# Two graph layers on one Trainium2 core: the edge gathers cut into chunks of 128 edges in place of 125

## The chip, the cores and the metric

The kernel runs on one core of a Trainium2 chip (trn2). The metric is the device time of one execution in microseconds (us). The profile is of one execution, and its engines are PE (TensorE matmul) with PEld (its weight loads), DVE (VectorE), ACT (ScalarE), POOL (GpSimd) and SP (SyncE, which only issues DMAs). Data moves on 16 DMA engines that all queues share.

## The reference

3125 nodes with 256 features pass through two layers. In each layer a graph aggregation is added to a dense path. The list of 53125 edges (25000 random pairs in both directions and one self-loop per node) is sorted by its target.

```python
# layer 0
msgs = edge_vals[:, None] * X[edge_src]                   # X = layernorm(x)
H = jax.ops.segment_sum(msgs, edge_dst, num_segments=N)
H = relu(jnp.dot(H, W) + b)
x = x + H + linear_attention(xn)                          # 4 heads, softmax over keys
x = x + moe(layernorm(x))                                 # 8 experts, all computed, top 2 weighted
# layer 1
proj = node_features @ w3.T + b3
agg = jax.ops.segment_sum(proj[edge_index[0]], edge_index[1], num_segments=n)
x = x + node_features @ w1.T + agg @ w2.T + attention_block(xn)
x = x + slice_attention(layernorm(x))
```

## The kernel before

Nodes are worked on in 25 tiles of 125. Layer 0 has a stage that makes keys and queries (the K stage), two short ones (context, fold), and a stage with the eight experts (the M stage), which also does the residual sums, the next normalisation and the table for layer 1. Layer 1 has a query stage, context and fold, a stage that does the rest of both sub-blocks tile by tile (the E stage), and a short end that writes the output.

The aggregation lies under those stages. The edges are cut into 425 chunks of 125, and five chunks make a group, 85 groups in all (`NCH`, `GK`, `NG`, lines 18 to 20). For each chunk POOL issues one indirect DMA (`fill`, line 655), which reads 125 rows of 1 KB out of a table in HBM by the index column `src_i[:, c]`. DVE builds for each chunk a 125 x 96 matrix that has the edge's weight (in layer 0) or one at the target's offset in a window of 96 nodes (`one_hots`, lines 1526 and 1529). PE multiplies the gathered rows by it, both halves of the features, and sums the five chunks in one bank (`group`, line 749). DVE adds the bank to the accumulator `HT` at the group's base node (`add`, line 1540). `next_and` is the one-hots of the following group and then the sum of this one.

The place of each group in the program is written out. `need(t)` is the number of groups that must be done before tile t can be read, and `M_CUM` and `E_CUM` spread the groups over the tiles of the M stage and the E stage. In the M stage a tile has eight slots, one for each expert, and `M_AT` says in which slots a group stands: (1, 3, 6) for three groups, (1, 3, 5, 6) for four. In the E stage a tile has two or three groups. POOL follows the same plan and runs ahead by three groups in the M stage and by two in the E stage. Between its gathers POOL also does the inverse square roots that each tile's normalisations wait for: lines 690 (`rt`), 641 (`st`) and 698 (`LN`). Its queue is in order, so such an operation stands behind the gathers that are ahead of it. In layer 0 the gathered rows go into a ring of 24 buffers (`KQ`), in layer 1 into one of 10 (`big`). A gather into a used buffer waits until PE has consumed it.

At the start SP issues three loads of the edge list (targets, sources, weights; line 545 by the helper `load`), each to 85 partitions of 625 values, one partition for each group. Behind them on the same queue are the ten loads of x: five blocks, each of 112 and of 13 partitions. DVE first does the statistics of block 0, then the index work on the edge list (`indices`, lines 1590 to 1604), then block 1, the tables that PE has transposed (`tables`, line 1612) and the other blocks. ACT normalises the tiles (line 1249), SP stores them to the table (line 559), and POOL's gathers start after that. `x_left` counts edges that do not fall into their group's window; a catch-up loop (`left_out`) runs if there are any.

Of the kernel before, what the change touches and what calls it, by code (L numbers as in the profile page):

```python
# [6 lines left out]
I32 = mybir.dt.int32  # L7
ALU = mybir.AluOpType
# [8 lines left out]
E = 53125  # L17
NCH = E // TK
GK = 5
NG = NCH // GK  # L20
W = 96
# [12 lines left out]

STEP = 36.75
BACK = 41.5
# [58 lines left out]
def build(nc, x, src, dst, edge_weight, W0g, b0g, wqkv, mem_kv, wout0, bout0, gout0, gpre, router, we1, be1,  # L95
# [15 lines left out]
    with ExitStack() as ctx:  # L111
# [12 lines left out]
        stg = sb("stg", [128, 2562])  # L124
        onehot = sb("onehot", [TK, 2, GK, W])
        src_i = sb("src_i", [TK, NCH], I32)
        dst_r = sb("dst_r", [TK, NCH])
        w_e = sb("w_e", [TK, NCH])
        tq = sb("tq", [TK, 2 * D])
        idx = sb("idx", [TK, 2, GK], I32)  # L130
        base = sb("base", [1, NG], I32)
        x_low, x_left, x_one = sb("x_low", [NG, 1]), sb("x_left", [NG, 1]), sb("x_one", [NG, 1])
        x_cnt = sb("x_cnt", [1, 1], I32)
        x_d = sb("x_d", [TK, GK])
        x_lowi = sb("x_lowi", [NG, 1], I32)
        iota = sb("iota", [TK, W])
        ident = sb("ident", [128, 128])
# [38 lines left out]
        def part(buf, at, shape):  # L176
# [7 lines left out]
            if len(shape) == 4:  # L184
# [4 lines left out]

        rows_ = part(big, 4096, [TK, 2, GK, D])  # L190
        rings = ([KQ[0:TK, 2 + i // 12, i % 12 * D:(i % 12 + 1) * D] for i in range(24)],
                 [rows_[:, i // GK, i % GK, :] for i in range(2 * GK)])
# [42 lines left out]
        s_in = Signal("s_in", unit=16)  # L235
        s_idx = Signal("s_indices", unit=16)
        s_x = [Signal(f"s_x{b}", unit=32) for b in range(NB)]
        s_w0 = Signal("s_w0", unit=16)
# [250 lines left out]
        r_rt = tq[0:NE, 0:D]  # L489
        e_i = KQ[0:NG, 0, 0:2 * GK * TK].bitcast(I32).rearrange("g (a k e) -> g a k e", a=2, k=GK)  # L490
        e_f = KQ[0:NG, 1, 0:3 * GK * TK].rearrange("g (a k e) -> g a k e", a=3, k=GK)
        e_rel, e_bad = (KQ[0:NG, 1, i * GK * TK:(i + 1) * GK * TK].rearrange("g (k e) -> g k e", k=GK) for i in (3, 4))
        mk, mv = small[:, 0:NM], small[:, NM:2 * NM]
# [46 lines left out]
        def _(sp):  # L540
# [5 lines left out]

            load(e_i[:, 1], dst.rearrange("(g k e) -> g k e", k=GK, e=TK), s_idx)
            load(e_i[:, 0], src.rearrange("(g k e) -> g k e", k=GK, e=TK), s_idx)
            load(e_f[:, 2], edge_weight.rearrange("(g k e) -> g k e", k=GK, e=TK), s_idx)
            xr = x.rearrange("(b t p) d -> b p t d", b=NB, p=TK)  # L550
# [64 lines left out]
        def _(pool):  # L615
# [33 lines left out]
            def fill(layer, g):  # L649

                for c in range(g * GK, (g + 1) * GK):
                    i, n = slot(layer, c)
                    if c >= SLOTS[layer]:
                        pool.wait_ge(*consumed(layer, c - SLOTS[layer]))
                    nc.gpsimd.indirect_dma_start(  # L655
                        out=rings[layer][i], out_offset=None, in_=table[layer],
                        in_offset=bass.IndirectOffsetOnAxis(ap=src_i[:, c:c + 1], axis=0),
                    ).then_inc(g_got[i].s, 16)
# [84 lines left out]
        def _(pe):  # L743
# [22 lines left out]
            def group(layer, g):  # L766


                at = group_bank(layer, g)

                pe.wait_ge(*g_oh[layer].done(g + 1))
                if bank_before(layer, g) is not None:
                    pe.wait_ge(*g_acc[layer].done(bank_before(layer, g) + 1))
                for k in range(GK):
                    i, n = slot(layer, g * GK + k)
                    pe.wait_ge(*g_got[i].done(n + 1))
                    for c in range(C):
                        ins = mm(bank(at, 128, W, c * W), rings[layer][i][:, c * 128:(c + 1) * 128],
                                 onehot[:, g % 2, k, :], k == 0 and c == 0, k == GK - 1)
                    ins.then_inc(g_agg[layer].s, 1)  # L780

# [22 lines left out]
            for a in range(3):  # L804
                for k in range(GK):
                    ins = tr(bank(a, TK, NG, k * NG), e_f[:, a, k, :])
                ins.then_inc(s_tT.s, 1)
# [678 lines left out]
        def _(dve):  # L1486
            v = nc.vector
            for s in (x_off, x_acc, c_er[0], k_sub, m_x, m_acc, q_lg, e_h, e_x, f_x, f_lg, h_ob):
                dve.sem_inc(s.s, s.credit)
            v.memset(rt[:, :, :], -1.0)  # L1490

# [27 lines left out]
            def one_hots(layer, g):  # L1519

                if g > 1:
                    dve.wait_ge(*g_agg[layer].done(g - 1))
                for k in range(GK):
                    c = g * GK + k
                    if layer == 0:
# [61 lines left out]
            def indices():  # L1587

                dve.wait_ge(*s_idx.done(3))
                v.tensor_copy(e_f[:, 0:2], e_i).then_inc(s_rel.s, 1)  # L1590
# [15 lines left out]
            def tables():  # L1606
# [3 lines left out]
                for a, o in enumerate((src_i, dst_r, w_e)):  # L1610
                    dve.wait_ge(*s_tT.done(a + 2))
                    v.tensor_copy(o[:, :].rearrange("e (g k) -> e g k", k=GK),
                                  bank(a, TK, NCH).rearrange("e (k g) -> e g k", k=GK)).then_inc(s_tab.s, 1)
                dve.wait_ge(*s_cnt.done(1))
                v.tensor_copy(x_cnt[:, :], bank(4, 1, 1)).then_inc(s_left.s, 1)

# [499 lines left out]
```

## Time and profile before

| | us |
|---|---|
| median of 3 runs | 1681.31 (1681.1 to 1685.22) |
| the profiled execution | 1681.66 |
| its span | 1679.9 |
| PE busy | 1464.0 (87%) |
| POOL busy | 1159.5 (69%) |
| DVE busy | 909.3 (54%) |
| ACT busy | 538.7 (32%) |
| gathers on POOL, layer 0 (425) | 524.7, 1235 ns each |
| gathers on POOL, layer 1 (425) | 517.3, 1217 ns each |

The span is the time from the first to the last instruction, and 1.8 us of the execution lie outside it. Busy time does not count the issue of an instruction: POOL's 0.30 us between two gathers stand as idle time that ended by "issue". A start-to-start distance of gathers is therefore more telling than the busy share. One fp32 matmul of the program shows as two records in the trace.

### The profile page before, as it was taken

The page shows a single profiled execution, that of the slowest core. Times are in us where ns is not written, and L with a number is a line of the kernel's source. Part 1 is how long each engine was busy: PE and PEld are TensorE (multiplying, and loading weights), DVE is VectorE, ACT ScalarE, POOL GpSimd, SP SyncE. Part 2 cuts the span into 40 slices and gives each one's busy share as a digit, 9 for nine tenths or more (in the row PEclk, how much of TensorE's full clock was granted, in tenths as well). Part 3 has the DMA queues.
Part 4 walks back from the last instruction along what each step waited for, and adds up shares of the span by engine and source line. Part 5 has one row for each costly group of instructions (what it writes and reads, how often), then busy time and mean ns, then how long its engine had stood idle before and what let it go on. Part 6 is the DMA issues. An engine that isn't in the chain of part 4 may idle for free. (4 is left out here: it accounts for less than half of the span.)

```text
span 1679.9 us, 27062 instructions
## 1 busy us (share of the span) xinstructions
PE 1464.0 (87%) x9314; PEld 1263.9 (75%) x9314; DVE 909.3 (54%) x3010; ACT 538.7 (32%) x1463; POOL 1159.5 (69%) x1024
## 2 busy tenths in 40 slices
PE   1777799999999999999969788789899998999769
PEld 0666798889898888888736676678787887888557
DVE  5554465666566565656459832345565555555512
ACT  2531343334243343334323310123333333333210
POOL 4674878778787878874067777588877787777140
PEclk9998999999999999999989997789999999999969
DMA  6733333333333333331034333233323332333102
GB/s 159 195 86 86 84 79 86 82 80 86 81 85 82 84 81 85 82 84 40 7 102 107 85 79 87 58 81 79 81 73 78 77 81 75 80 78 81 44 9 74
DMA packets 133763, 136.22 MB, mean 81 GB/s; under 512 B 81741, under 2 KB 107103, under 8 KB 133627
## 3 DMA queue, kind: packets, MB, share of 16 engines
q0 software_dynamic: 108800, 109.79, 25.8%
q1 hardware_dynamic: 23624, 23.74, 4.9%
q8 instruction: 76, 1.25, 0.3%
q10 hardware_dynamic: 1202, 0.95, 0.3%
q14 instruction: 61, 0.49, 0.1%
HBM read 123.89 MB, written 9.60 MB: 79 GB/s over the span
## 5 line engine op out<-in xcount | busy, mean ns | idle before, releaser
L655 POOL DMA_INDIRECT big<-table,src_i x425 | 517.3, 1217 | 155.3 <-issue 97.6
L655 POOL DMA_INDIRECT KQ<-table,src_i x425 | 524.7, 1235 | 133.3 <-issue 112.4
L749 PE MATMUL pb<-stg,big 128*128 128x125 f32 x2400 | 318.7, 280 | 0.5 <-ACT stg L1240 0.5
L749 PEld LDWEIGHTS pb<-stg,big 128*128 128x128 f32 x2400 | 296.5, 195 | 7.0 <-issue 1.4
L749 PEld LDWEIGHTS pb<-onehot,big 125*128 125x128 f32 x1700 | 210.0, 196 | 42.5 <-DMA big<-table,src_i 33.1
L749 PE MATMUL pb<-onehot,big 125*128 125x96 f32 x1700 | 218.7, 280 | 25.9 <-DMA big<-table,src_i 24.4
L1350 ACT ACTIVATE stg<-pb,vT 128x125 f32<-128x125 f32 x400 | 124.0, 362 | 286.5 <-PE pb L749 286.2
L749 PEld LDWEIGHTS pb<-onehot,KQ 125*128 125x128 f32 x1700 | 202.0, 192 | 14.2 <-issue 10.8
L749 PE MATMUL pb<-big,stg 128*125 128x256 f32 x800 | 208.4, 384 | 0.4 <-ACT stg L1350 0.4
L749 PE MATMUL pb<-onehot,KQ 125*128 125x96 f32 x1700 | 202.2, 274 | 1.2 <-issue 0.6
L1873 DVE SCALAR_TENSOR_TENSOR X<-pb,rt,X 125x256 f32<-125x256 f32 x200 | 95.9, 480 | 115.0 <-PE pb L749 114.9
L749 PEld LDWEIGHTS pb<-big,stg 128*125 128x125 f32 x800 | 138.6, 191 | 14.0 <-ACT stg L1350 0.8
L1526 DVE TENSOR_SCALAR onehot<-iota,dst_r,w_e 125x96 f32<-125x96 f32 x425 | 116.3, 378 | 2.1 <-issue 1.3
L749 PE MATMUL pb<-big 128*125 128x256 f32 (+2 forms) x416 | 106.0, 410 | 0.0
L753 PE MATMUL pb<-ident,stg 125*128 125x125 f32 (+3 forms) x264 | 54.9, 296 | 55.0 <-DVE stg L1510 36.7
L749 PE MATMUL pb<-WA,fsx 128*125 128x512 f32 x200 | 97.6, 611 | 1.4 <-ACT fsx L1240 1.4
L1540 DVE TENSOR_TENSOR HT<-HT,pb 128x192 f32 x170 | 59.4, 349 | 67.6 <-PE pb L749 66.5
L749 PEld LDWEIGHTS pb<-big 128*125 128x125 f32 (+1 forms) x416 | 84.3, 210 | 14.2 <-issue 0.9
L753 PEld LDWEIGHTS pb<-ident,stg 125*128 125x128 f32 (+3 forms) x264 | 35.0, 166 | 79.3 <-DVE stg L1510 53.5
L1529 DVE TENSOR_SCALAR onehot<-iota,dst_r 125x96 f32<-125x96 f32 x425 | 88.5, 296 | 0.3 <-issue 0.2
L1432 ACT ACTIVATE big<-pb,small 128x125 f32<-128x125 f32 x200 | 59.5, 364 | 47.2 <-PE pb L749 47.0
L1240 ACT ACTIVATE fsx<-pb 128x250 f32<-128x250 f32 x75 | 28.5, 380 | 133.0 <-PE pb L753 132.8
(281 smaller groups left out, 1892.7 us busy)
## 6 DMA issues: line engine op xcount, KB each, us to landing
KQ<-table,src_i POOLq DMA_INDIRECT x425, 4.2
big<-table,src_i POOLq DMA_INDIRECT x425, 4.1
big<-in_L_ffn_w_dram SPq DMA_DIRECT2D x2, 2048.0 KB, 14.9
table<-tq SPq DMA_DIRECT2D x25, 125.0 KB
out_dram<-stg SPq DMA_DIRECT2D x25, 125.0 KB
X<-in_x_dram SPq DMA_DIRECT2D x5, 560.0 KB
table<-XN SPq DMA_DIRECT2D x5, 560.0 KB
stg<-in_L_mix_W_dram SPq DMA_DIRECT2D x2, 1024.0 KB, 6.4
```

The lines of the kernel that those rows point to most:

```text
L655: nc.gpsimd.indirect_dma_start(out=rings[layer][i], out_offset=None, in_=table[layer], in_offset=bass.IndirectOffsetOnAxis(ap=src_i[:, c:c ...
L749: return pe.matmul(o, l, r, start=start, stop=stop, skip_group_check=True)
L753: return pe.transpose(o, i, ident[0:k, 0:k])
L1240: return nc.scalar.activation(o, i, ACT.Copy)
L1350: ins = nc.scalar.activation(m_gb[e % 2][:, a, :], bank(e % 2, 128, TK, a * TK), ACT.Gelu, bias=vT[:, b:b + 1])
L1432: ins = nc.scalar.activation(e_gb[:, a, :], bank(2 + (a // 2) % 2, 128, TK, (a % 2) * TK), ACT.Gelu, bias=bm[:, a:a + 1])
L1526: ins = v.tensor_scalar(onehot[:, g % 2, k, :], iota[:, :], dst_r[:, one(c)], w_e[:, one(c)], ALU.is_equal, ALU.mult)
L1529: ins = v.tensor_scalar(onehot[:, g % 2, k, :], iota[:, :], dst_r[:, one(c)], None, ALU.is_equal)
L1540: v.tensor_tensor(o, o, i, ALU.add)\
L1873: v.scalar_tensor_tensor(out=Xt, in0=bank(2 + e % 2, TK, D), scalar=rt[:, u, e:e + 1], in1=Xt, op0=ALU.mult, op1=ALU.add).then_inc(m_acc.s, 1)
```

## The change

A chunk has 128 edges. 53125 edges make 416 chunks, the last one with 5 edges and 123 that are padded, in 84 groups, and the last group has one chunk in place of five. The padded edges have source 0, weight 0 and target -1, so that their offset matches no column of the window. They count as outside the window, and their number (635, with the group's four missing chunks) is subtracted from the count of edges left over. `STEP`, the average number of target nodes in a group, goes from 36.75 to 37.625, and with it and `NG` the plans `M_CUM` and `E_CUM` are computed anew. DVE fills partitions 64 to 83 of the three index buffers at the start, SP waits for that, and then issues for each array one load of 83 partitions of 640 values and one of 5 values. The index buffers' two scratch arrays move to another part of `KQ`.

```diff
-NCH = E // TK
+EC = 128
+NCH = -(-E // EC)
 GK = 5
-NG = NCH // GK
+NG = -(-NCH // GK)
+FULL = E // (GK * EC)
+REST = E - FULL * GK * EC
+PADS = NG * GK * EC - E
...
-STEP = 36.75
+STEP = 37.625
...
-            load(e_i[:, 1], dst.rearrange("(g k e) -> g k e", k=GK, e=TK), s_idx)
-            load(e_i[:, 0], src.rearrange("(g k e) -> g k e", k=GK, e=TK), s_idx)
-            load(e_f[:, 2], edge_weight.rearrange("(g k e) -> g k e", k=GK, e=TK), s_idx)
+            sp.wait_ge(*s_pad.done(1))
+            at = FULL * GK * EC
+            for o, v in ((e_i[:, 1], dst), (e_i[:, 0], src), (e_f[:, 2], edge_weight)):
+                load(o[0:FULL], v[0:at].rearrange("(g k e) -> g k e", k=GK, e=EC), s_idx)
+                load(o[FULL:NG, 0, 0:REST], v[at:E].rearrange("(a e) -> a e", a=1), s_idx)
...
-                for c in range(g * GK, (g + 1) * GK):
+                for c in range(g * GK, min((g + 1) * GK, NCH)):
...
-                for k in range(GK):
+                last = min(GK, NCH - g * GK) - 1
+                for k in range(last + 1):
...
-                                 onehot[:, g % 2, k, :], k == 0 and c == 0, k == GK - 1)
-                    ins.then_inc(g_agg[layer].s, 1)
+                                 onehot[:, g % 2, k, :], k == 0 and c == 0, k == last)
+                    ins.then_inc(g_agg[layer].s, GK - k if k == last else 1)
...
+            v.memset(e_i[64:NG, 0], 0)
+            v.memset(e_f[64:NG, 2], 0.0)
+            v.memset(e_i[64:NG, 1], -1).then_inc(s_pad.s, 1)
...
-                dve.wait_ge(*s_idx.done(3))
+                dve.wait_ge(*s_idx.done(6))
...
-                v.tensor_copy(x_cnt[:, :], bank(4, 1, 1)).then_inc(s_left.s, 1)
+                v.tensor_scalar(x_cnt[:, :], bank(4, 1, 1), float(PADS), None, ALU.subtract).then_inc(s_left.s, 1)
```

SP's queue at the very start of the program, before the change (the loads go to the index buffers in `KQ` and to `X`):

```order
L545 DMA KQ<-in_dst_dram 85x625
L545 DMA KQ<-in_src_dram 85x625
L545 DMA KQ<-in_edge_weight_dram 85x625
L545 DMA X<-in_x_dram 112x5x256
L545 DMA X<-in_x_dram 13x5x256
```

The same place with the change:

```order
L551 DMA KQ<-in_dst_dram 83x640
L551 DMA KQ<-in_dst_dram 1x5
L551 DMA KQ<-in_src_dram 83x640
L551 DMA KQ<-in_src_dram 1x5
L551 DMA KQ<-in_edge_weight_dram 83x640
L551 DMA KQ<-in_edge_weight_dram 1x5
L551 DMA X<-in_x_dram 112x5x256
L551 DMA X<-in_x_dram 13x5x256
```

Three loads ahead of x have become six, and the large ones go from 85 partitions to 83. A wait for DVE's fill stands ahead of all of them.

POOL in the M stage of layer 0, from the second normalisation of one tile on, before the change (`table0` is the table of layer 0; x10 are ten gathers in a row):

```order
L655 DMA KQ<-table0,src_i 125x256 x10
L698 TENSOR_TENSOR LN<-st2,neghalf 125x1
L690 TENSOR_TENSOR rt<-rt,neghalf 125x1
L655 DMA KQ<-table0,src_i 125x256 x5
L641 TENSOR_TENSOR st<-st,neghalf 125x1
L655 DMA KQ<-table0,src_i 125x256 x15
L698 TENSOR_TENSOR LN<-st2,neghalf 125x1
```

The same tile of the M stage with the change:

```order
L663 DMA KQ<-table0,src_i 128x256 x10
L706 TENSOR_TENSOR LN<-st2,neghalf 125x1
L698 TENSOR_TENSOR rt<-rt,neghalf 125x1
L663 DMA KQ<-table0,src_i 128x256 x5
L649 TENSOR_TENSOR st<-st,neghalf 125x1
L663 DMA KQ<-table0,src_i 128x256 x10
L706 TENSOR_TENSOR LN<-st2,neghalf 125x1
```

The tile that had four groups (5 and 15 gathers) now has three (5 and 10). In the M stage as a whole, leaving its first tile aside, five tiles had four groups, 17 had three, and the last one two. With the change three have four groups, and all others three, the last of which is the group with a single chunk. In the E stage 11 of the 25 tiles had three groups and 14 two, and with the change it is 10 and 15.

## Rows read from the trace of the kernel before

**Rows 1.** Stages: us, busy (x) of PE, PEld, DVE, ACT, POOL; clock, DMA share, GB/s.

```profile
0.00:44.90 44.90, 5.11 (x25) 4.20 (x25) 22.25 (x99) 14.27 (x27) 17.82 (x21) 1.00 0.65 161
...
430.00:630.00 200.00, 196.51 (x1353) 175.85 (x1352) 123.50 (x428) 75.62 (x196) 160.92 (x142) 0.98 0.32 83
...
1075.76:1566.30 490.54, 445.88 (x2896) 390.59 (x2895) 263.97 (x813) 167.15 (x478) 382.91 (x340) 0.96 0.31 78
```

**Rows 2.** Timeline of the start: start us, us, engine, instruction [idle before <-releaser].

```profile
0.93 0.38 SPq L545 DMA_DIRECT2D KQ<-in_dst_dram  x1
...
2.00 0.14 DVE L1490 MEMSET rt<- 125x96 f32 x1 [2.00 <-issue]
...
16.37 1.73 DVE L1640 BATCH_NORM_STATS2 bs<-X 125x6 f32<-125x256 f32 x5 [13.86 <-DMA X<-in_x_dram]
...
44.88 2.07 PE L749 MATMUL pb<-fsx,stg 128*125 128x256 f32 x4 [10.79 <-ACT stg L1240]
```

**Rows 3.** Short stretches, columns as in rows 1; the last two numbers are DMA.

```profile
2.80:3.70 0.90, 0.00 (x0) 0.00 (x0) 0.00 (x0) 0.00 (x0) 0.90 (x2) 1.00 0.31 111
8.00:10.00 2.00, 0.00 (x0) 0.00 (x0) 0.00 (x0) 0.00 (x0) 0.48 (x1) 1.00 1.11 229
23.50:26.50 3.00, 3.00 (x16) 3.00 (x16) 2.79 (x12) 0.00 (x0) 0.00 (x0) 1.00 0.34 117
49.00:50.00 1.00, 1.00 (x5) 0.71 (x4) 0.24 (x2) 0.00 (x0) 0.00 (x0) 1.00 1.01 312
1636.60:1637.40 0.80, 0.80 (x6) 0.69 (x5) 0.42 (x1) 0.00 (x0) 0.00 (x0) 1.00 0.32 97
```

**Rows 4.** DMA issues by line: tile, engine, count, KB each.

```profile
rows<-in_L_gnn_b_dram ACTq DMA_DIRECT2D x1, 125.0 KB
```

**Rows 5.** Groups of DVE instructions: count, busy us, mean ns.

```profile
L2051 DVE MEMSET HT<- 128x512 f32 x1 | 0.5, 485 | 0.2 <-issue 0.2
```

**Rows 6.** Gathers of 150 to 780 us: duration ns min/median/max, then idle ahead of them.

```profile
L655 POOL DMA_INDIRECT KQ<-table,src_i x370: 1207/1211/1467, 154.1 to 771.2; - x185
...
  issue: 89.0, 308
  PE pb L749: 18.3, 60
```

**Rows 7.** Timeline of POOL in the M stage.

```profile
370.72 0.58 POOL L690 TENSOR_TENSOR rt<-rt,neghalf 125x1 f32<-125x1 f32 x1 [0.59 <-DVE rt L1790]
...
396.10 0.58 POOL L690 TENSOR_TENSOR rt<-rt,neghalf 125x1 f32<-125x1 f32 x1 [0.59 <-DVE rt L1790]
...
411.47 1.21 POOL L655 DMA_INDIRECT KQ<-table,src_i  x1 [0.30 <-issue]
412.98 1.21 POOL L655 DMA_INDIRECT KQ<-table,src_i  x1 [0.30 <-issue]
...
429.01 0.58 POOL L690 TENSOR_TENSOR rt<-rt,neghalf 125x1 f32<-125x1 f32 x1 [0.59 <-DVE rt L1790]
```

**Rows 8.** Timeline of PE in the M stage.

```profile
428.93 0.43 PE L753 MATMUL pb<-ident,XN 125*128 125x125 f32 x2 [3.44 <-DVE XN L1842]
...
451.95 2.37 PE L749 MATMUL pb<-onehot,KQ 125*128 125x96 f32 x20
454.15 1.08 PE L749 MATMUL pb<-stg,big 128*128 128x125 f32 x8
```

**Rows 9.** Who waited for whom: us in total, times, longest us.

```profile
DVE XN L1842 <- POOL LN L698: 35.1, 19, 5.8
```

**Rows 10.** Timeline of DVE in the E stage, one row per tile, three tiles running.

```profile
1364.30 0.42 DVE L2023 TENSOR_TENSOR X<-X,stg 125x256 f32<-125x256 f32 x1
1383.26 0.41 DVE L2023 TENSOR_TENSOR X<-X,stg 125x256 f32<-125x256 f32 x1
1404.75 0.42 DVE L2023 TENSOR_TENSOR X<-X,stg 125x256 f32<-125x256 f32 x1
```

**Rows 11.** The tile after those, columns as in rows 1.

```profile
1404.75:1425.44 20.69, 20.06 (x118) 17.15 (x117) 10.53 (x34) 7.80 (x26) 14.06 (x14) 0.88 0.27 68
```

More of the change, by code:

```diff
@@ L17 @@
 E = 53125
-NCH = E // TK
+EC = 128
+NCH = -(-E // EC)
 GK = 5
-NG = NCH // GK
+NG = -(-NCH // GK)
+FULL = E // (GK * EC)
+REST = E - FULL * GK * EC
+PADS = NG * GK * EC - E
+assert NG == FULL + 1 and REST < EC
 W = 96
@@ L124, in build @@
         stg = sb("stg", [128, 2562])
[L125 to L128, printed above, removed]
+        onehot = sb("onehot", [EC, 2, GK, W])
+        src_i = sb("src_i", [EC, NG * GK], I32)
+        dst_r = sb("dst_r", [EC, NG * GK])
+        w_e = sb("w_e", [EC, NG * GK])
         tq = sb("tq", [TK, 2 * D])
-        idx = sb("idx", [TK, 2, GK], I32)
+        idx = sb("idx", [EC, 2, GK], I32)
         base = sb("base", [1, NG], I32)
@@ L133, in build @@
         x_cnt = sb("x_cnt", [1, 1], I32)
-        x_d = sb("x_d", [TK, GK])
+        x_d = sb("x_d", [EC, GK])
         x_lowi = sb("x_lowi", [NG, 1], I32)
-        iota = sb("iota", [TK, W])
+        iota = sb("iota", [EC, W])
         ident = sb("ident", [128, 128])
@@ L186, in part @@
             return v
-        rows_ = part(big, 4096, [TK, 2, GK, D])
-        rings = ([KQ[0:TK, 2 + i // 12, i % 12 * D:(i % 12 + 1) * D] for i in range(24)],
+        rows_ = part(big, 4096, [EC, 2, GK, D])
+        rings = ([KQ[0:EC, 2 + i // 12, i % 12 * D:(i % 12 + 1) * D] for i in range(24)],
                  [rows_[:, i // GK, i % GK, :] for i in range(2 * GK)])
@@ L236, in build @@
         s_idx = Signal("s_indices", unit=16)
+        s_pad = Signal("s_padded")
         s_x = [Signal(f"s_x{b}", unit=32) for b in range(NB)]
@@ L489, in build @@
         r_rt = tq[0:NE, 0:D]
-        e_i = KQ[0:NG, 0, 0:2 * GK * TK].bitcast(I32).rearrange("g (a k e) -> g a k e", a=2, k=GK)
-        e_f = KQ[0:NG, 1, 0:3 * GK * TK].rearrange("g (a k e) -> g a k e", a=3, k=GK)
-        e_rel, e_bad = (KQ[0:NG, 1, i * GK * TK:(i + 1) * GK * TK].rearrange("g (k e) -> g k e", k=GK) for i in (3, 4))
+        e_i = KQ[0:NG, 0, 0:2 * GK * EC].bitcast(I32).rearrange("g (a k e) -> g a k e", a=2, k=GK)
+        e_f = KQ[0:NG, 1, 0:3 * GK * EC].rearrange("g (a k e) -> g a k e", a=3, k=GK)
+        e_rel, e_bad = (KQ[0:NG, 2, i * GK * EC:(i + 1) * GK * EC].rearrange("g (k e) -> g k e", k=GK) for i in (0, 1))
         mk, mv = small[:, 0:NM], small[:, NM:2 * NM]
@@ L805, in _ @@
                 for k in range(GK):
-                    ins = tr(bank(a, TK, NG, k * NG), e_f[:, a, k, :])
+                    ins = tr(bank(a, EC, NG, k * NG), e_f[:, a, k, :])
                 ins.then_inc(s_tT.s, 1)
@@ L1522, in one_hots @@
                     dve.wait_ge(*g_agg[layer].done(g - 1))
-                for k in range(GK):
-                    c = g * GK + k
+                for c in range(g * GK, min((g + 1) * GK, NCH)):
+                    k = c % GK
                     if layer == 0:
@@ L1612, in tables @@
                     v.tensor_copy(o[:, :].rearrange("e (g k) -> e g k", k=GK),
-                                  bank(a, TK, NCH).rearrange("e (k g) -> e g k", k=GK)).then_inc(s_tab.s, 1)
+                                  bank(a, EC, NG * GK).rearrange("e (k g) -> e g k", k=GK)).then_inc(s_tab.s, 1)
                 dve.wait_ge(*s_cnt.done(1))
-                v.tensor_copy(x_cnt[:, :], bank(4, 1, 1)).then_inc(s_left.s, 1)
+                v.tensor_scalar(x_cnt[:, :], bank(4, 1, 1), float(PADS), None, ALU.subtract).then_inc(s_left.s, 1)
             def vectors():
```

## The prediction, made before the changed kernel was run

> **What bounds the kernel now.** I read the windows by stage first. The reader is to see that in a long stage no engine but PE and POOL is near full, and that the first 44.9 us hold almost nothing of PE [rows 1]. So the run has a start that waits for data, and then stages. The profiled execution took 1681.66 us with a span of 1679.9, and the median of the runs shown is 1681.31; I sum against 1681.66.
>
> *Start.* DVE sits idle 13.86 us until block 0 of x has landed, at 16.37 [rows 2]. From there on DVE, then ACT, work without a large gap, and PE's steady work begins at 44.88 [rows 2]. Everything later, the gathers too, hangs on this chain, so whatever delays x's block 0 moves the whole program by as much.
>
> *M stage.* PE's busy share looks like the bound (196.5 of 200 us), but POOL is the engine that never rests: a gather lasts 1.21 us and the next starts 0.30 later, 1.51 from start to start, and of the 370 gathers here none waits for anything longer (89.0 us in 308 times, 18.3 in 60, both 0.3 each) [rows 6, 7]. The operation `rt`, once per tile, shows the period: 25.38 us from 370.72 to 396.10 with 15 gathers, 32.91 to 429.01 with 20 [rows 7]. The difference, 7.53, is five gathers. PE pays it in two portions: its own 2.20 for the fifth group of matmuls [rows 8], and then gaps like that of 3.44 at 428.93, where it waits for DVE's normalised tile, which waits for POOL's `LN` behind the gathers [rows 8, 9]. A tile with three groups takes PE about as long as POOL, so both bound it.
>
> *E stage.* A tile with two groups takes 18.96 us (1364.30 to 1383.26) and one with three 21.49 [rows 10]. Counted as 1.51 each, the gathers fill most of the 490.5 us (340 POOL instructions, 382.9 us of busy time, and 0.3 more per gather) [rows 1]. Some of the tiles that follow a long one take 20.69, with a mean clock of 0.88, where part of the tile ran at 1.2 GHz in place of 2.4 [rows 11].
>
> **The change part by part.**
>
> *Fewer groups, M stage.* Of the tiles after the first, five had four groups and three have now: -2 x 7.53 = -15.1. The last tile had two groups and has now three, of which the last is a single chunk: PE's 2.20 for 20 records make 0.44 a chunk, +0.44 (POOL has no more than one gather more there). Sum -14.6. Behind POOL's surplus is PE at nearly the same period, so tiles of three groups gain nothing.
>
> *Fewer groups, E stage.* One three-group tile becomes a two-group one: -2.5. The chance of the slow clock behind it (1.7 us in four of eleven cases) makes -0.6. The last group has four chunks less at the end, where POOL is done: -1.8. Sum -4.9. The bounds are -4.0 (nine chunks of PE at 0.44, nothing else) and -13.6 (nine gathers of POOL at 1.51, if POOL alone sets the stage). I take -4.9, by the tile rows.
>
> *Price of a gather.* No row shows one of 128 rows. All of those with 125 take 1.21 us. From below, 1.21 or a trifle less; from above, in proportion, 1.21 x 128/125, +29 ns. I take +7 ns, nearer the row, since part of the 1.21 must be fixed. In the M stage, 361 gathers all on the path make +2.5, in the E stage 286 with half of them on it +1.0. Sum +3.5, bounds 0 and +10.5 + 8.3 = +18.8. The matmuls contract over 128 in place of 125 rows in the same number of columns, the one-hots have 96 columns as before: nothing. Nine fewer chunks of one-hots on DVE lie beside PE: nothing.
>
> *The fill and the wait at the start.* DVE's first instruction is at 2.00. A fill of 512 columns takes 0.485 us [rows 5], so three of 640 columns take 3 x 0.485 x 640/512 = 1.8, and SP can issue at 3.9 in place of 0.93 [rows 2]: +2.9. Queued behind the wait are all SP loads, x with them.
>
> *The edge loads.* This is the term that decides. While only they run (2.8 to 3.7) the DMA share is 0.31, five of 16 engines, at 111 GB/s, 22 for each [rows 3]. Later in the start (23.5 to 26.5) the share is 0.34, again five engines, at 117 GB/s: x's part on those five comes last, since it was queued behind the edge loads there [rows 3]. The output stores, of 125 partitions, also show 0.32, while the stores of 112 partitions show 1.01, all engines [rows 3]. So the rows of a DMA from SP are dealt out in equal shares to a number of engines that divides their count: 85 = 5 x 17, 125 = 5 x 25, 112 = 16 x 7. 83 is prime, and its only share is one engine.
>
> The Trainium skill ("DMA: Bandwidth & Descriptors", section "Why a DMA increments its semaphore by 16 and not by 1") says that the largest number up to 16 that divides the slowest dimension on both sides is taken, and that 127 partitions go to one engine. By it the sum is the same. The three counts in rows 3 agree, and a prime one is in no row here.
>
> One engine then moves 3 x 83 x 2560 bytes = 637 KB ahead of x. At 22 to 23.4 GB/s that is 27 to 29 us, say 28. Behind it in the same queue is its share of x's block 0 (7 of 112 partitions and one of 13, 8 x 5 KB = 40 KB): 1.8. It also serves ACT's loads, of which three are 125 KB on five engines [rows 4]; with the small ones about 110 KB, at most 4.8, of which I take 4. With 1.0 from issue to first bytes (0.93 to the second microsecond) and an estimated 1.5 from the last bytes to the end of the wait: 3.9 + 1.0 + 28 + 1.8 + 4 + 1.5 = 40.2 in place of 16.4. The shift is +23.8. Nothing hides it: DVE has only the fills and small constants, PE and ACT wait for DVE. Behind block 0 the other blocks need 1.8 us each on that engine, and DVE some 5, so DVE sets the pace as before.
>
> Bounds: without ACT's share and at 23.4 GB/s +19. If the engine moves only what each moved while all were busy (229/16 = 14.3 GB/s, 8 to 10 us [rows 3]) it is 787 KB / 14.3 = 55, and the shift +45. I stay near 23 GB/s, since the other engines have nothing to do meanwhile. If the loads are spread after all, the shift is the fill with three more issues, +4.
>
> *Sum.* 1681.66 - 14.6 - 4.9 + 3.5 + 23.8 + 0.1 (640 in place of 625 columns in DVE's index work) = 1689.6. With the median 0.35 lower, 1689.
>
> **The rivals.**
>
> *The loads are spread (the result is faster).* Place: the first 16 us. If 83 partitions are cut unevenly over several engines, x lands at about 20 and the saved gathers remain: 1689.6 - 23.8 + 4 = 1670. From a shift under 15.9 us on the result is below the time before, under 10.9 by more than 0.3%. For it: unequal cuts would be natural. Against it: with unequal cuts 85 or 125 rows would not leave eleven engines idle [rows 3].
>
> *POOL alone sets the E stage.* Then -13.6 in place of -4.9, and with a start at its lower bound 1689.6 - 8.7 - 4.8 = 1676. For it: POOL's occupation. Against it: a two-group tile takes 18.96 although ten gathers take 15.1.
>
> *Gathers grow in proportion.* +18.8 in place of +3.5: 1705. For it: POOL prepares an entry for each row. Against it: no gather varies with its rows in this trace.
>
> *The single engine is slow.* +45 in place of +23.8 at most, about +38 as a middle: 1704. For it: 14.3 GB/s in a full system. Against it: it runs alone.
>
> *The padding is counted wrongly*, and the catch-up loop runs: a group's 640 sorted targets span about 38 nodes of a window of 96, and the 635 padded ones are subtracted exactly. If it ran, it would add milliseconds. I give it next to nothing.
>
> **How the numbers follow.** The forecast, 1680 to 1698 with 1689 likeliest, has 0.46; spread loads 0.12; POOL's full gain 0.13; dearer gathers 0.16; a slow engine 0.12; the loop 0.01. A measurement of this kernel tells about 0.3%, 5 us, from no change, so "same" is 1676.3 to 1686.4. Faster: 0.12, and half of POOL's full gain, 0.07, together 0.19. Same: the other half, and 0.18 of the forecast's lower part, 0.24. Slower: 0.28 of the forecast and the two dear cases with the loop, 0.57. The range is 1674 to 1708; it leaves out most of the spread loads and the extremes above.
>
> **What would show it.** In the profile after, the DMA share between 6 and 30 us should be near 1/16 to 0.15 and about 23 GB/s for the edge loads, DVE's first statistics should start near 40, and PE's steady work near 69. In the M stage `rt` should be 32.9 apart three times, not five. The gather's median tells its price directly, 1.21 or 1.24. The E stage should be some 5 us shorter. The prediction is wrong if x lands before 30 or after 50, or if the gather's median moves by more than 0.02.

## The result: 1598.4 us, 4.9% faster, far outside the predicted range

The changed kernel takes 1598.43 us (median of four runs, 1597.46 to 1603.28) against 1681.2 for the kernel before on the same chip (1677.45 to 1685.22). The ratio is 0.9513, with a 95% interval of 0.9484 to 0.9542. The forecast was 1689 with a range of 1674 to 1708, so the sign was wrong too: about 90 us that the sum does not know of were gained.

The page of the kernel after: busy time by engine, the DMA queue of the gathers (packets, MB, share of 16 engines) and a gather's median time to landing (the last number, us):

```profile
span 1596.2 us, 26875 instructions
...
PE 1415.1 (89%) x9242; PEld 1233.4 (77%) x9242; DVE 893.6 (56%) x2993; ACT 538.7 (34%) x1463; POOL 925.2 (58%) x1006
...
q0 software_dynamic: 39936, 109.11, 23.6%
...
KQ<-table,src_i POOLq DMA_INDIRECT x416, 2.8
```

And of the kernel before, the queue of the gathers and their time to landing, which the prediction did not use:

```profile
q0 software_dynamic: 108800, 109.79, 25.8%
...
KQ<-table,src_i POOLq DMA_INDIRECT x425, 4.2
```

The same 109 MB now travel in 39936 packets instead of 108800: 48 for each of 832 gathers where there were 128 for each of 850. A gather lands after 2.8 us, not 4.2. And POOL spends less on each. The gathers of 150 to 780 us in the kernel after (duration ns min/median/max, then POOL's idle time ahead of them):

```profile
L663 POOL DMA_INDIRECT KQ<-table,src_i x362: 942/946/1201, 154.8 to 750.9; - x181
  issue: 85.6, 282
  PE pb L757: 21.6, 58
```

POOL's timeline in the M stage after (start us, us, instruction, idle before and what ended it):

```profile
430.55 0.67 POOL L698 TENSOR_TENSOR rt<-rt,neghalf 125x1 f32<-125x1 f32 x1 [2.76 <-DVE rt L1802]
...
441.88 0.94 POOL L663 DMA_INDIRECT KQ<-table,src_i  x1 [0.30 <-issue]
443.13 0.95 POOL L663 DMA_INDIRECT KQ<-table,src_i  x1 [0.30 <-issue]
...
455.72 0.67 POOL L698 TENSOR_TENSOR rt<-rt,neghalf 125x1 f32<-125x1 f32 x1 [2.76 <-DVE rt L1802]
```

A gather of 128 rows takes 0.946 us, where one of 125 took 1.211 [rows 6]; from start to start it is 1.25 (441.88 to 443.13), where it was 1.51 [rows 7]. POOL now sits idle 2.76 us until DVE releases `rt` in a tile of three groups, where it was 0.59 [rows 7]. It has turned from the engine that hardly rests into one with slack.

What bounds the long stages after, in the columns of rows 1 (the second is the E stage's 24 tiles, the third lies in the start):

```profile
430.00:630.00 200.00, 200.00 (x1415) 182.06 (x1415) 125.91 (x450) 78.41 (x206) 133.19 (x148) 1.00 0.31 88
1046.25:1481.68 435.43, 421.44 (x2876) 375.54 (x2875) 256.13 (x802) 167.14 (x478) 308.32 (x330) 1.00 0.30 87
14.00:26.00 12.00, 0.00 (x0) 0.00 (x0) 0.00 (x0) 0.00 (x0) 0.00 (x0) 1.00 0.07 25
```

The timeline of the start after, and DVE's in the E stage, one row per tile, three tiles running:

```profile
5.11 11.29 SPq L551 DMA_DIRECT2D KQ<-in_src_dram  x2
...
22.82 18.75 SPq L551 DMA_DIRECT2D X<-in_x_dram  x10
...
40.10 1.73 DVE L1652 BATCH_NORM_STATS2 bs<-X 125x6 f32<-125x256 f32 x5 [35.47 <-DMA X<-in_x_dram]
...
68.67 1.64 PE L757 MATMUL pb<-fsx,stg 128*125 128x256 f32 x3 [10.77 <-ACT stg L1249]
...
1282.24 0.42 DVE L2035 TENSOR_TENSOR X<-X,stg 125x256 f32<-125x256 f32 x1
...
1299.94 0.42 DVE L2035 TENSOR_TENSOR X<-X,stg 125x256 f32<-125x256 f32 x1
...
1318.80 0.41 DVE L2035 TENSOR_TENSOR X<-X,stg 125x256 f32<-125x256 f32 x1
```

In the M stage PE is busy for all of 200 us, and POOL for 133 instead of 161 [rows 1]. The E stage's 24 tiles take 435.4 us where they took 490.5 [rows 1]: one with two groups 17.70 (1282.24 to 1299.94; others 17.89) instead of 18.96, one with three 18.86 instead of 21.49 [rows 10]. The mean clock of the stage is 1.00, where it was 0.96. The start did what was forecast: one engine of 16 at 25 GB/s (a DMA share of 0.07), x's block 0 at 40.10 and PE's steady work at 68.67, 23.79 later than before [rows 2].

The time between fixed points of the traces, in us (from the start; PE's first steady matmul; the first and the last tile of the M stage; the first and the last tile of the E stage; the end). The column e2 is the experiment below whose gathers have 125 rows again:

| stretch | before | after | difference | e2 | e2 − before |
|---|---|---|---|---|---|
| start | 44.88 | 68.67 | +23.8 | 68.84 | +24.0 |
| to the M stage | 107.2 | 107.1 | −0.1 | 107.1 | −0.1 |
| M stage, 24 tiles | 650.3 | 609.5 | −40.9 | 636.9 | −13.4 |
| to the E stage (attention, layer 1's context) | 273.3 | 261.0 | −12.3 | 274.4 | +1.0 |
| E stage, 24 tiles | 490.5 | 435.4 | −55.1 | 480.0 | −10.6 |
| end | 113.6 | 114.5 | +0.9 | 118.2 | +4.6 |
| span | 1679.9 | 1596.2 | −83.7 | 1685.4 | +5.5 |

### The profile page after: what moved, and what is told of

It is laid out like the page before. It is cut to its first block and busy times, and to the rows that moved or that the text cites. A ratio compares the mean times of both kernels' runs of the same rounds, so it can differ in the third digit from the quotient of the medians.

```text
span 1596.2 us, 26875 instructions
## 1 busy us (share of the span) xinstructions
PE 1415.1 (89%) x9242; PEld 1233.4 (77%) x9242; DVE 893.6 (56%) x2993; ACT 538.7 (34%) x1463; POOL 925.2 (58%) x1006
## 3 DMA queue, kind: packets, MB, share of 16 engines
q0 software_dynamic: 39936, 109.11, 23.6%
## 5 line engine op out<-in xcount | busy, mean ns | idle before, releaser
L663 POOL DMA_INDIRECT big<-table,src_i x416 | 409.9, 985 | 181.0 <-issue 91.7
L663 POOL DMA_INDIRECT KQ<-table,src_i x416 | 397.1, 955 | 139.8 <-issue 109.4
L757 PEld LDWEIGHTS pb<-onehot,big 128*128 128x128 f32 x1664 | 201.7, 194 | 16.8 <-DMA big<-table,src_i 7.5
L757 PE MATMUL pb<-onehot,big 128*128 128x96 f32 x1664 | 204.7, 277 | 6.1 <-DMA big<-table,src_i 5.4
L757 PEld LDWEIGHTS pb<-onehot,KQ 128*128 128x128 f32 x1664 | 198.3, 192 | 14.7 <-issue 11.3
L757 PE MATMUL pb<-onehot,KQ 128*128 128x96 f32 x1664 | 198.1, 274 | 1.2 <-issue 0.6
L757 PEld LDWEIGHTS pb<-big,stg 128*125 128x125 f32 x800 | 136.6, 188 | 13.6 <-ACT stg L1359 0.8
L1538 DVE TENSOR_SCALAR onehot<-iota,dst_r,w_e 128x96 f32<-128x96 f32 x416 | 110.9, 341 | 2.2 <-issue 1.3
L757 PE MATMUL pb<-big 128*125 128x256 f32 (+2 forms) x416 | 96.6, 383 | 0.0
L1541 DVE TENSOR_SCALAR onehot<-iota,dst_r 128x96 f32<-128x96 f32 x416 | 84.6, 279 | 0.3 <-issue 0.2
L649 POOL TENSOR_TENSOR st<-st,neghalf 125x1 f32<-125x1 f32 x75 | 42.6, 573 | 47.8 <-DVE st L1517 46.7
```

Of the source, the lines that this page charges most:

```text
L649: nc.gpsimd.tensor_tensor(st_[:, 8:9], st_[:, 7:8], neghalf[:, 0:1], ALU.pow).then_inc(out.s, 1)
L663: nc.gpsimd.indirect_dma_start(out=rings[layer][i], out_offset=None, in_=table[layer], in_offset=bass.IndirectOffsetOnAxis(ap=src_i[:, c:c ...
L757: return pe.matmul(o, l, r, start=start, stop=stop, skip_group_check=True)
L1538: ins = v.tensor_scalar(onehot[:, g % 2, k, :], iota[:, :], dst_r[:, one(c)], w_e[:, one(c)], ALU.is_equal, ALU.mult)
L1541: ins = v.tensor_scalar(onehot[:, g % 2, k, :], iota[:, :], dst_r[:, one(c)], None, ALU.is_equal)
```

## Experiments

My theory after the result (A): a gather of 128 rows costs POOL less than one of 125 because of its number of rows, and all the unexpected gain comes from this price. In what way the price depends on the number, I left to the fourth experiment; the forms that I wrote down for it did not have the largest divisor among them. The rival (B): the price of a gather is as before in its nature, and the gain comes from the chunks, groups and the plan.

**Only the gathers of before, padded (e1).** The kernel before, with its 425 chunks of 125 edges and its loads; each gather fetches 128 rows, of which the last three are row 0 of the table and are read by nothing.

```diff
-        src_i = sb("src_i", [TK, NCH], I32)
+        src_i = sb("src_i", [128, NCH], I32)
...
-        rows_ = part(big, 4096, [TK, 2, GK, D])
-        rings = ([KQ[0:TK, 2 + i // 12, i % 12 * D:(i % 12 + 1) * D] for i in range(24)],
+        rows_ = part(big, 4096, [128, 2, GK, D])
+        rings = ([KQ[0:128, 2 + i // 12, i % 12 * D:(i % 12 + 1) * D] for i in range(24)],
...
-                        ins = mm(bank(at, 128, W, c * W), rings[layer][i][:, c * 128:(c + 1) * 128],
+                        ins = mm(bank(at, 128, W, c * W), rings[layer][i][0:TK, c * 128:(c + 1) * 128],
...
+            once.done(v.memset(src_i[96:128, :], 0))
...
```

> The kernel before, chunks of 125 edges in 85 groups and its old start; only each gather also fetches three rows that no matmul reads, so that it has 128 rows. Theory A, the price of a gather: the gather of 128 rows takes 0.95 us on POOL in place of 1.21 and lands after 2.8 in place of 4.1, and that alone made the change fast. Then this kernel has the whole gain without the late start: 1598 - 24 (start) + 8 (nine chunks more per layer, 0.44 us of PE each) = 1582. Theory B, the plan: the gain comes from fewer and more evenly spread groups of 128 edges. Then this kernel stays at 1681, or rises by the three rows.

Measured: 1584.4 us (1582.01 to 1585.37), ratio 0.9436 (0.942 to 0.9452). Three rows more in each gather, with one small fill of their indices, make the kernel before 94 us faster. Its gathers from 150 to 780 us:

```profile
L655 POOL DMA_INDIRECT KQ<-table,src_i x370: 942/946/1015, 156.3 to 732.4; - x185
```

And its page, the gathers' queue:

```profile
q0 software_dynamic: 40800, 111.47, 24.1%
```

The count and the plan of the groups are those of before, so B falls: the price is in the number of rows.

**The change without its gathers of 128 (e2).** The changed kernel, but each gather fetches 125 of its 128 rows. Three edges of each chunk are left out of the sums. POOL also fills the gather buffers with zeros at the start, and DVE's index work and the gathers wait for that; the rest is the changed kernel's.

```diff
+            nc.gpsimd.memset(KQ[:, 2:4, :], 0.0).then_inc(s_const.s, 1)
...
-                        out=rings[layer][i], out_offset=None, in_=table[layer],
-                        in_offset=bass.IndirectOffsetOnAxis(ap=src_i[:, c:c + 1], axis=0),
+                        out=rings[layer][i][0:125], out_offset=None, in_=table[layer],
+                        in_offset=bass.IndirectOffsetOnAxis(ap=src_i[0:125, c:c + 1], axis=0),
...
+            pool.wait_ge(*s_const.done(9))
...
+                dve.wait_ge(*s_const.done(9))
```

> The changed kernel with its plan, its padding and its late start, but each gather fetches only the first 125 of its 128 rows (the last three edges of each chunk use stale rows, a part of the sum is left out). Theory A: the gather costs 1.21 us again, POOL bounds the M and E stages again, and the time is the sum of the prediction without its +3.5: about 1686. Theory B: the time stays near 1598.

Measured: 1689.32 us (1687.1 to 1695.82), ratio 1.0078 (1.0056 to 1.0101). Its gathers in the same stretch, then the queue on its page:

```profile
L664 POOL DMA_INDIRECT KQ<-table,src_i x367: 1207/1211/1469, 149.6 to 781.9; - x184
```

```profile
q0 software_dynamic: 106496, 107.46, 25.0%
```

This is the kernel that I had forecast: slower, by the late start, with gathers at the old 1.211. The fill costs nothing that shows: the start is 68.84 long, and 68.67 in the changed kernel. What is left as the difference, the rows of a gather, is worth 1689.3 − 1598.4 = 90.9 us by medians and 89.2 by the spans. The two kernels were timed in different sessions, in which the kernel before had medians of 1677.9 and 1681.2; by the ratios the difference is 95.

**The edge loads in pieces that divide (e3).** The changed kernel; each load of the edge data is cut into 80 and 3 partitions.

```diff
-                load(o[0:FULL], v[0:at].rearrange("(g k e) -> g k e", k=GK, e=EC), s_idx)
+                full = v[0:at].rearrange("(g k e) -> g k e", k=GK, e=EC)
+                for lo, hi in ((0, 80), (80, FULL)):
+                    load(o[lo:hi], full[lo:hi], s_idx)
```

> The changed kernel with each edge load of 83 partitions cut into 80 and 3. If the one engine that a prime number of partitions leaves is what delays x, block 0 lands near 12 us in place of 40 and the time falls by the same: 1598 - 28 = 1570. If the delay comes from the fill and the six issues ahead of x, it falls by less than 3.

Measured: 1579.3 us (1575.88 to 1580.17), ratio 0.9412 (0.9396 to 0.9427), 19 below the changed kernel. Two windows while the loads run, in the columns of rows 1, and its timeline with SP's issue of x and DVE's wait for it:

```profile
5.00:8.00 3.00, 0.00 (x0) 0.00 (x0) 0.00 (x0) 0.00 (x0) 3.00 (x1) 1.00 0.94 292
10.00:17.00 7.00, 0.00 (x0) 0.00 (x0) 0.00 (x0) 0.00 (x0) 0.00 (x0) 1.00 1.01 237
```

```profile
7.22 12.86 SPq L551 DMA_DIRECT2D X<-in_x_dram  x10
...
18.11 1.73 DVE L1654 BATCH_NORM_STATS2 bs<-X 125x6 f32<-125x256 f32 x5 [13.47 <-DMA X<-in_x_dram]
```

The share goes from 0.07 to full, so 83 as one piece was the cause of the late start, or of 22 of its 24 us: PE's steady work begins at 46.69 here, at 68.67 in the changed kernel and at 44.88 before. I had expected x at 12 and a gain of 28; it came at 18.11. While it was under way all 16 engines were full at 237 GB/s, so block 0 may have shared them with what is queued around it; that isn't shown.

**Ten sizes in one kernel (e4).** The changed kernel, where gather number c fetches a number of rows that changes in turn: 128, 127, 126, 125, 124, 120, 112, 96, 64, 32. Edges beyond that number are left out of the sums, and the fill of e2 is in it too.

```diff
+SIZES = (128, 127, 126, 125, 124, 120, 112, 96, 64, 32)
...
+                    r = SIZES[c % len(SIZES)]
-                        out=rings[layer][i], out_offset=None, in_=table[layer],
-                        in_offset=bass.IndirectOffsetOnAxis(ap=src_i[:, c:c + 1], axis=0),
+                        out=rings[layer][i][0:r], out_offset=None, in_=table[layer],
+                        in_offset=bass.IndirectOffsetOnAxis(ap=src_i[0:r, c:c + 1], axis=0),
```

> The changed kernel with gathers of 128, 127, 126, 125, 124, 120, 112, 96, 64 and 32 rows in turn (the other rows of a chunk are stale, part of the sum is left out); it is for the duration of each size on POOL. Theory A1, an even deal to 16 engines: 128, 112, 96, 64, 32 cost 0.95 or less and fall with the count, and 127 to 120 cost 1.2. Theory A2, powers of two only: 112 and 96 are dear too. Theory A3, a cost for each odd remainder: 124 and 120 (multiples of 4 and 8) are cheap. Theory A4, a special case of exactly 128 rows: all others are dear.

Measured in a single run: 1697.93 us. POOL's timeline, one turn of ten in this order of sizes:

```profile
452.24 1.00 POOL L666 DMA_INDIRECT KQ<-table,src_i  x1 [0.17 <-issue]
453.54 2.56 POOL L666 DMA_INDIRECT KQ<-table,src_i  x1 [0.30 <-issue]
456.41 0.99 POOL L666 DMA_INDIRECT KQ<-table,src_i  x1 [0.30 <-issue]
457.70 1.21 POOL L666 DMA_INDIRECT KQ<-table,src_i  x1 [0.30 <-issue]
459.22 1.30 POOL L666 DMA_INDIRECT KQ<-table,src_i  x1 [0.31 <-PE pb L761]
460.82 0.99 POOL L666 DMA_INDIRECT KQ<-table,src_i  x1 [0.30 <-PE pb L761]
462.11 0.96 POOL L666 DMA_INDIRECT KQ<-table,src_i  x1 [0.30 <-issue]
463.38 0.93 POOL L666 DMA_INDIRECT KQ<-table,src_i  x1 [0.30 <-issue]
464.61 0.91 POOL L666 DMA_INDIRECT KQ<-table,src_i  x1 [0.30 <-issue]
465.82 0.87 POOL L666 DMA_INDIRECT KQ<-table,src_i  x1 [0.30 <-issue]
```

None of the forms that I had written down fits all ten: 126 and 120 are nearly as cheap as 128, and 124 is dearer than 125. What fits is the largest divisor up to 16 of the number of rows: 126 = 14 x 9, 124 = 4 x 31, 120 = 15 x 8, 112 = 16 x 7, 127 = 1 x 127. The more rows in one share (2, 4, 6, 7, 8, 9, 25, 31, 127), the longer, but for the step from 8 rows to 9, where both take about the same here: 0.87, 0.91, 0.93, 0.96, 0.97 to 1.02 for 8, 0.99 for 9, 1.21, 1.30, 2.56 (medians over the whole run). Since this rule was drawn from these rows, the next two kernels test it.

**126 rows (e8) and 127 rows (e9).** The kernel before as in e1, with one dummy row and with two. By the divisor 126 is cheap, and 127, one row short of the best size, is the dearest of all; by any rule that grows with the rows they lie between their neighbours. Against e1 (e9 has 127 in the place of 126):

```diff
-        rows_ = part(big, 4096, [128, 2, GK, D])
-        rings = ([KQ[0:128, 2 + i // 12, i % 12 * D:(i % 12 + 1) * D] for i in range(24)],
+        rows_ = part(big, 4096, [126, 2, GK, D])
+        rings = ([KQ[0:126, 2 + i // 12, i % 12 * D:(i % 12 + 1) * D] for i in range(24)],
...
-                        in_offset=bass.IndirectOffsetOnAxis(ap=src_i[:, c:c + 1], axis=0),
+                        in_offset=bass.IndirectOffsetOnAxis(ap=src_i[0:126, c:c + 1], axis=0),
```

> The kernel before with one row more in each gather, 126 rows. Theory D, the divisor: POOL's time for a gather follows the rows of one share, where the rows are dealt to the largest number of engines up to 16 that divides them (126 = 14 x 9, 125 = 5 x 25, 124 = 4 x 31, 127 = 1 x 127). Then a gather of 126 takes 0.99 and the kernel 1585. Rival theory E: only an even deal to all 16 engines, as with 128 and 112, is cheap, and what the sizes in turn showed for 126 and 120 came from their neighbours. Then it stays at 1678.

Measured: 1593.64 us (1589.36 to 1596.4), ratio 0.9465 (0.9433 to 0.9497).

> The kernel before with two rows more in each gather, 127 rows, a prime. Theory D: one share of 127 rows, 2.56 us on POOL in place of 1.21, so that gathers start 2.86 apart and POOL bounds all stages with gathers: 370 x 1.35 = +500 in the M stage, 305 x 1.35 = +410 in the E stage, +190 in the two stages ahead of them, near 2770 in all. Theory E or a price by the row: 1681 to 1690.

Measured in a single run: 2761.71 us. The gathers of e8 from 150 to 780 us and its queue, then the gathers of e9's second layer with who waited for them (us in total, times) and its queue:

```profile
L655 POOL DMA_INDIRECT KQ<-table,src_i x370: 993/998/1240, 154.5 to 735.5; - x185
```

```profile
q0 software_dynamic: 54400, 109.79, 24.4%
```

```profile
L655 POOL DMA_INDIRECT big<-table,src_i x425: 2544/2548/2686, 1390.6 to 2637.2; - x142
...
  PEld pb L749: 401.3, 210
  PE pb L749: 367.3, 210
...
DMA to landing us min/median/max: 9.6/10.3/13.4
```

```profile
q0 software_dynamic: 448800, 117.07, 23.6%
```

Both come out by the divisor: 0.998 and 2.548 us for a gather, and with 127 rows PE stands and waits. e8 was expected at 1585 and is 9 us above that, and 9.2 above e1. By the traces the place is the E stage, whose 24 tiles in e1 and then in e8 are, in the columns of rows 1:

```profile
1030.80:1469.20 438.40, 424.88 (x2896) 378.59 (x2895) 258.30 (x812) 167.13 (x478) 318.79 (x339) 0.99 0.30 89
...
1030.10:1477.80 447.70, 426.48 (x2896) 378.33 (x2895) 258.80 (x812) 167.32 (x478) 332.82 (x339) 0.99 0.30 86
```

Most two-group tiles take 17.7 to 18.1 us in e1 and 18.5 to 18.95 in e8, so there the 52 ns between 126 and 128 rows seem to bring POOL near the bound again. e1 and e8 ran in different sessions, and the intervals of their ratios overlap, so of the 9.2 us only the part in the E stage is placed.

**x's block 0 ahead of the edge loads (e6), and padded gathers with cut loads (e7).** e6 is e3 with block 0 of x issued ahead of DVE's fill and of the edge data. e7 is e1 with its edge loads cut into 80 and 5 partitions.

```diff
+            xr = x.rearrange("(b t p) d -> b p t d", b=NB, p=TK)
+            for lo, hi in ((0, 112), (112, TK)):
+                load(X[lo:hi, 0:BT, :], xr[0, lo:hi], s_x[0])
             sp.wait_ge(*s_pad.done(1))
             ...
-            for b in range(NB):
+            for b in range(1, NB):
```

And e7 against e1:

```diff
-            load(e_i[:, 1], dst.rearrange("(g k e) -> g k e", k=GK, e=TK), s_idx)
             ...
+            for o, v in ((e_i[:, 1], dst), (e_i[:, 0], src), (e_f[:, 2], edge_weight)):
+                v = v.rearrange("(g k e) -> g k e", k=GK, e=TK)
+                for lo, hi in ((0, 80), (80, NG)):
+                    load(o[lo:hi], v[lo:hi], s_idx)
```

> The kernel with the edge loads cut into 80 and 3 partitions, and x's block 0 issued first, ahead of the wait for the fill and of the edge loads. In the kernel with the cut loads, x landed at 18.1 us and the last edge load at about 13. DVE needs block 0 first and then the edges. If the start is a plain queue, block 0 lands at 6 or 7, the edge work begins when the edges are there, at 13 or 14, in place of 21, and the time falls by 7: 1572. If the blocks of x that follow bound DVE (all of x and the edges are 3.8 MB, some 16 us at 230 GB/s), it falls by 3 or less: 1576.

Measured: 1571.35 us (1568.6 to 1573.59), ratio 0.9336 (0.9306 to 0.9366), the fastest kernel of this study. Its DVE timeline:

```profile
5.83 1.73 DVE L1656 BATCH_NORM_STATS2 bs<-X 125x6 f32<-125x256 f32 x5 [1.19 <-DMA X<-in_x_dram]
...
12.01 0.83 DVE L1606 CAST KQ<-KQ 84x1280 f32<-84x1280 int32 x1 [2.88 <-DMA KQ<-in_edge_weight_dram]
...
18.73 1.41 DVE L1656 BATCH_NORM_STATS2 bs<-X 125x6 f32<-125x256 f32 x4 [2.03 <-DMA X<-in_x_dram]
```

> The kernel before with three rows more in each gather (the first experiment, 1584.4) and its three edge loads of 85 partitions cut into 80 and 5, so that 80 of them go to 16 engines and not to five. Theory: x, behind them in the queue, landed at 16.4 and lands at about 14: 1582. It also is the partner of the kernel with chunks of 128 and cut loads (1579.3): what is left between the two is the nine chunks per layer and the fill. Rival: five engines were the whole delay, x lands at 9 and the time is 1577.

Measured: 1577.3 us (1575.73 to 1579.59), ratio 0.9377 (0.9347 to 0.9406). x landed at 10.67, and the time is the rival's 1577, not the theory's 1582: the five engines of 85 partitions were the greater part of x's delay in the kernel before too. e6 starts DVE 12.3 us sooner than e3 (5.83 for 18.11) and gains 8; DVE then stands 2.88 us for the edge data and 2.03 for the next block. Two things stay open. x landed 7.4 us later in e3 than in e7, though the fill delays SP by only 3.1 (4.07 for 0.93). And x's block 0 first gained nothing in the padded kernel (e10 below, 1577.49).

**What chunks of 128 edges are worth by themselves (e10, e11).** e10 is the kernel before with gathers padded to 128 rows, loads in 80 and 5 partitions and x's block 0 first. e11 is e6 once more, on the same chip. Only the size of the chunks, and the fill and the plan's numbers that go with it, tell them apart: e10 is e7 with e6's edit of the order of x, and against e11 it has

```diff
-EC = 128
-NCH = -(-E // EC)
+NCH = E // TK
...
-NG = -(-NCH // GK)
+NG = NCH // GK
...
```

> The kernel before with its chunks of 125 edges in 425 gathers, each gather of 128 rows (three rows that nothing reads), the edge data loaded in pieces of 80 and 5 partitions, and x's block 0 issued ahead of them. Its start, its gathers and its plan are then those of the run below but for one thing: 125 edges a chunk instead of 128. Theory (chunks of 128 save PE the fifth group of nine chunks' tiles and two gathers' worth of POOL in each layer, about 4 us in the M stage and 3 in the E stage): 1575 to 1580, that is 4 to 9 us above the run below, with M tiles of three groups at 25.2 us and of four at 27.4. Rival (the chunking itself is worth nothing, PE's work per target decides): within 1 us of the run below.

> The changed kernel with its edge data loaded in pieces of 80 and 3 partitions and x's block 0 issued ahead of them, once more, beside the run above on the same chip. Both theories: 1571 (1568 to 1574); it is the partner of the comparison above, and 4 to 9 us below it by the theory, equal to it by the rival.

Measured: e10 1577.49 us (1576.24 to 1578.57), ratio 0.9404 (0.9378 to 0.943); e11 1573.2 (1570.88 to 1575.91), ratio 0.9375 (0.9348 to 0.9402). The difference of the medians is 4.3 us; no run of e11 is as long as any of e10, though the intervals of the two ratios overlap. Between the fixed points of the table, e11 is 3.3 us shorter than e10 in the M stage (609.65 for 612.98), 4.0 to the E stage and 1.5 in the E stage, and gives back 5.5 in the start and the end. Of these, 2.1 lie ahead of PE's steady work (40.36 for 38.30): DVE stands 3.13 us for the edge data in e11, which SP loads only after the fill, and does not stand in e10. The rest is untraced, and the start differs between two runs of one and the same kernel as well (PE's steady work at 39.65 in e6 and 40.36 in e11). So the edit's own idea, fewer and fuller chunks, is worth some 4 us of the 83 with the fill that it needs, and up to 9 in the stages alone.

## Why the prediction was wrong, point by point

**The bound was read rightly.** In the M stage POOL set the period of the tiles with four groups, and it set part of the E stage. The proof is what a cheaper gather frees: against e2 the M stage lost 27.5 us, the stretch to the E stage 13.3 and the E stage 44.5, with the same tiles and groups. One place was left out: the first two of the M stage's 24 tiles took 58.1 us before, 58.8 in e2 and 50.0 after (31.71 and 26.40, 31.79 and 27.04, 26.36 and 23.59), so they hold 8 of the 41 us that the stage lost. Its tiles of three groups lost only 0.2 each (25.38 to 25.17), since PE takes about as long as POOL there.

**The step that failed: "Price of a gather".** I wrote "from below, 1.21 or a trifle less; from above, in proportion", took +7 ns, and gave the term +3.5 with bounds of 0 and +18.8. Measured is −265 ns a gather, and the term is −90.9 us. POOL is busy with gathers for 214 us less than in e2 (807 for 1021), and 91 of them come through in the time; the rest became POOL's slack. The lower bound had no reason: I took the nearest row for an unseen size and excluded a gain, although every gather in the trace had the same 125 rows and none showed what another number costs. It also missed that with that much slack the bound moves: after it, an M tile of three groups takes 25.17 us and one of four 27.41, and the 2.24 between them is PE's 2.20 for one more group [rows 8] (the tile's fourth, which the prediction calls the fifth), not five gathers of 1.51.

**The same rule, applied to one queue only.** I had read from rows 3 that SP's loads are dealt to a number of engines that divides the rows, and used it for 83 against 85. I did not ask it of 128 against 125, in the operation of the engine that I had named as the bound. The Trainium skill ("DMA: Bandwidth & Descriptors", section "Why a DMA increments its semaphore by 16 and not by 1") states the rule of the largest divisor for DMAs from POOL as well as for those from SP. The runs agree in the price of indirect gathers: 125 rows cost 1.211 us, 126 0.998, 127 2.548 and 128 0.946. Which engines carried the rows of a gather, no view of these runs shows; the shares are worked out from the counts. The same section of the Trainium skill also tells of an exception, by which POOL gives some direct copies 16 engines with the count divided by 16 and rounded up. For these gathers no run shows it: by it 125, 126, 127 and 128 rows would all have eight in the largest share and, if the share makes the price, cost the same.

**The profile of before had a sign.** 108800 packets for 850 gathers are 128 each, and the landing of 4.2 us stood there. Neither says by itself what 128 rows would do, but both say that there was something to explain: a gather of 125 rows that needs 128 packets isn't "one per row" in any plain way. I argued the rival of prices in proportion away by "no gather varies with its rows", and that sentence held against my own value too.

**The start: right.** The forecast was x at 40.2 and a shift of 23.8; measured were 40.10 and 23.79 [rows 2]. One engine at 25 GB/s (I had said 22 to 23.4) moved the edge data, and SP was held 11.29 us in issuing the sources, so that x was only issued from 22.82 on. e3 confirms the cause by taking it away. That the sum came within 0.1 us is luck in part: at 25 GB/s its three terms for that engine, 787 KB, make 31.5 us and not 33.8, and the other 2.3 lie somewhere that I haven't traced. The rival of spread loads is out, and so are the slow engine and the padding.

**The plan: right in kind.** With the old price, e2 shows the M stage at −13.4 (forecast −14.6) and the E stage at −10.6 (forecast −4.9, bounds −4.0 and −13.6). With −13.6 for it, "POOL alone sets the E stage" was thus closer than the tile rows that I chose. Against it, the end of e2 was 4.6 longer, which I have not traced, and by its median e2 lies 11 us above the kernel before of its session, where the sum without the price of a gather gives +4.4 (+5.5 by the spans of the table). That e2's 1689.3 is the very number of the forecast is luck. With the new price the terms shrink, since one group more costs 2.24 and not 7.53.

**The context stage of layer 1 was not in the sum.** The stretch to the E stage lost 12.3 us, and e2, with gathers of 125 rows, does not (+1.0): this is gathers too (PE's weight loads waited 14.2 us for rows of layer 1 in it before, and 6.9 after), and I had no term for a stage that waits for them outside M and E.

**The chances.** "Faster" had 0.19, all of it from spread loads and POOL's full gain, and neither came about. What came about had no rival at all, because the price of a gather, and with it each rival about it, was bounded from one side only.

## What to carry to other kernels

Before a DMA, from SP or an indirect one from POOL, gets its number of rows or partitions, divide it by its largest divisor up to 16: here 128 rows cost POOL 0.946 us, 125 1.211 and 127 2.548, and 83 partitions in one piece cost the start 22 us. Where the count is a bad one, gather a few rows that nothing reads (three of them were worth 94 us here, and two would have cost more than 1000), or cut the load in two pieces of which the large one is a multiple of 16. And when an operation on the bound changes size, bound its price downwards as well as upwards, above all if the same trace shows another queue in which the size decides.

## What the runs showed of the hardware that I had not expected

The packets of the gathers follow the largest share, not the rows. Per gather the queue's totals give 48 for 128 rows (40800/850), 64 for 126 (54400/850), 128 for 125 (106496/832) and 528 for 127 (448800/850). All four are 16 x (share/4 rounded up, plus 1), with shares of 8, 9, 25 and 127. The factor 16 is there for every size, also for the one that has a single share. The same formula gives 93760 for e4's mix of ten sizes, and its page says:

```profile
q0 software_dynamic: 93760, 90.96, 20.3%
```

POOL's time goes with these packets over four sizes: 0.946, 0.998, 1.211 and 2.548 us for 48, 64, 128 and 528 of them are 3.3 ns for each beyond 48 in all three steps (52/16, 265/80 and 1602/480), over a fixed part of about 0.79 us. It isn't the whole of it: by the formula 112 and 96 rows have 48 packets like 128, and 64 and 32 rows have 32 packets both, yet in e4 they take 0.96, 0.93, 0.91 and 0.87 us. And 120 rows with 48 packets cost there as much as 126 with 64. The formula was found behind the runs and only e4's total tests it; what POOL spends its time on isn't shown.

The landing goes the same way: 2.8 us for 128 rows, 2.9 for 126, 4.1 to 4.2 for 125 and 10.3 to 10.7 for 127. And the clock's spells at the lower level went with the waits: the granted clock of the E stage is 0.96 before [rows 1] and 1.00 after, so part of that stage's gain is PE running at 2.4 GHz in tiles that held some time at 1.2. How much of the 55 us that part is, no run here separates. An estimate of its upper end: a mean of 0.96 is 8% of 490.5 us at the lower level, 39 us, of which PE at the higher one would save half, 20.
